# Router and low-rank projection with the weights as stationary side, the first batch's part ahead of the second batch's turning

### What does this kernel compute?

```python
x = x + _L1_attn_ref(_layernorm(x), ...)          # selective scan, 1024 channels x 16 states
x = x + _L1_ffn_ref(_layernorm(x), ...)           # below

def _L1_ffn_ref(x, base_w, base_b, A, B, router_w):     # R = 64, E = 16 experts, TOP_K = 2
    base_out = jnp.einsum('bsi,oi->bso', x, base_w) + base_b
    res_hidden = jnp.einsum('bsi,ri->bsr', x, A)
    logits = jnp.einsum('bsi,ei->bse', x, router_w)
    probs = jax.nn.softmax(logits, axis=-1)
    topw, topi = jax.lax.top_k(probs, TOP_K)
    topw = topw / (jnp.sum(topw, axis=-1, keepdims=True) + 1e-06)
    combine = jnp.sum(jax.nn.one_hot(topi, num_experts) * topw[..., None], axis=-2)
    delta = jnp.einsum('bse,bsr,eor->bso', combine, res_hidden, B)
    return base_out + delta * SCALING
```

### What was edited?

The 80 weights become the stationary side: four matmuls of 512 tokens give the low-rank values and logits of a whole batch, with the 80 features on the partitions. ScalarE copies them to LGT, TensorE turns them back in four pieces of 128 tokens, and ScalarE copies these to LG, one copy for each batch. The first batch's product is issued ahead of the turning of the second batch's tiles. Of the base products, the first now stands between the two batches' turnings back, and three more follow before the first turning of Z, where one did; the loop over the tiles issues the other four from its third step on.

```diff
--- before.py
+++ after.py
@@ -321,6 +321,7 @@
         R8 = at(o, 4 * NT).rearrange("p (q i) -> p q i", q=4); o += 4 * NT
         Z = at(o, 2 * NE * RR).rearrange("p (k e r) -> p k e r", k=2, e=NE)
         ZF = at(o, 2 * NE * RR).rearrange("p (k c n) -> p k c n", k=2, c=8); o += 2 * NE * RR
+        LGT = at(o, NB * S, LC).rearrange("p (b t) -> p b t", b=NB)
         ZT = at(o, 2 * NE * RR).rearrange("p (k c n) -> p k c n", k=2, c=8); o += 2 * NE * RR
         assert o <= R0 + 24576
 
@@ -354,6 +355,7 @@
             sem(n) for n in ("dbp_done", "da_done", "dbu_done", "scan_done", "g_done", "ysum", "y_done"))
         abs_done = sem("abs_done")
         wo_ps, x_scan = sem("wo_ps"), sem("x_scan")
+        lgt_ps, lgt_ev = sem("lgt_ps"), sem("lgt_ev")
         lg_ps, lg_ev, lg_sub, lg_exp, route_done, z_done, z_tr, z_ev, out_ps, out_done, st_out = (
             sem(n) for n in ("lg_ps", "lg_ev", "lg_sub", "lg_exp", "route_done", "z_done", "z_tr", "z_ev", "out_ps",
                              "out_done", "st_out"))
@@ -918,7 +920,7 @@
             dve.wait_ge(bias_done, 1)
             r8 = lambda q: R8[:, q, :]
             rb = lambda a, n: a.unsqueeze(2).broadcast_to([P, NT, n])
-            dve.wait_ge(lg_ev, NT)
+            dve.wait_ge(lg_ev, NB)
             own.step(V.tensor_reduce(r8(0), LG[:, :, RR:LC], AXX, ALU.max))
             own.wait()
             V.tensor_tensor(PB, LG[:, :, RR:LC], rb(r8(0), NE), ALU.subtract).then_inc(lg_sub, 1)
@@ -1349,10 +1351,14 @@
                     diagonal(k + 1)
             silu_gate(NK - 1)
 
-            evac_ln(3)
-            for i in range(NT):
-                act.wait_ge(lg_ps, i + 1)
-                A.activation(LG[:, i, :], bank(4 + i % 2)[:, 0:LC], ACT.Copy).then_inc(lg_ev, 1)
+            for b in range(NB):
+                evac_ln(3, range(TS_ * b, TS_ * b + TS_))
+                act.wait_ge(lgt_ps, b + 1)
+                A.activation(LGT[:, b, :], bank(4 + b)[0:LC], ACT.Copy).then_inc(lgt_ev, 1)
+            for b in range(NB):
+                act.wait_ge(lg_ps, b + 1)
+                A.activation(LG[:, TS_ * b:TS_ * b + TS_, :], bank(2 + b)[:, 0:TS_ * LC].rearrange("p (t n) -> p t n", t=TS_),
+                             ACT.Copy).then_inc(lg_ev, 1)
             act.wait_ge(lg_sub, 1)
             A.activation(PB, PB, ACT.Exp).then_inc(lg_exp, 1)
             for i in range(NT):
@@ -1687,16 +1693,27 @@
                 out_scan(1, i, c, bank(2 + i), c == WO_REST[0], c == WO_REST[-1])
 
 
-            transpose_ln(3, range(2, NT))
+            def logits(b):
+
+                pe.wait_ge(ln_ev, 3 * NT + TS_ * (b + 1))
+                for c in range(EC):
+                    mm = T.matmul(bank(4 + b)[0:LC], LA[:, c, :], XNT[:, c, b * S:b * S + S], start=(c == 0), stop=(c == EC - 1))
+                mm.then_inc(lgt_ps, 1)
+
+            def turn_logits(b):
+
+                pe.wait_ge(lgt_ev, b + 1)
+                for t in range(TS_):
+                    mm = T.transpose(bank(2 + b)[:, LC * t:LC * t + LC], LGT[:, b, t * P:t * P + P], ident[0:LC, 0:LC])
+                mm.then_inc(lg_ps, 1)
+
+            transpose_ln(3, range(2, TS_))
             pe.wait_ge(x_scan, NADD)
             pe.wait_ge(ld_moe, 64)
-            pe.wait_ge(ln_ev, 4 * NT)
-            for i in range(NT):
-                if i >= 2:
-                    pe.wait_ge(lg_ev, i - 1)
-                for c in range(EC):
-                    mm = T.matmul(bank(4 + i % 2)[:, 0:LC], XNT[:, c, i * P:i * P + P], LA[:, c, :], start=(c == 0), stop=(c == EC - 1))
-                mm.then_inc(lg_ps, 1)
+            logits(0)
+            transpose_ln(3, range(TS_, NT))
+            logits(1)
+            turn_logits(0)
             out_bank = lambda i: bank((0, 1, 6, 7)[i % 4])
 
             def base(i):
@@ -1707,8 +1724,10 @@
                     T.matmul(out_bank(i), XNT[:, c, i * P:i * P + P], BW[:, c, :], start=(c == 0), stop=False)
 
             base(0)
-            base(1)
-            pe.wait_ge(lg_ev, NT)
+            turn_logits(1)
+            for i in range(1, TS_):
+                base(i)
+            pe.wait_ge(lg_ev, NB)
             for i in range(NT + 1):
                 if i < NT:
                     pe.wait_ge(z_done, i + 1)
@@ -1722,7 +1741,7 @@
                     for c in range(8):
                         mm = T.matmul(out_bank(i - 1), ZT[:, (i - 1) % 2, c, :], BF[:, c, :], start=False, stop=(c == 7))
                     mm.then_inc(out_ps, 1)
-                if i + 2 < NT:
+                if 2 <= i < NT - 2:
                     base(i + 2)
 
 # ---- launch: one core; weights laid out with the contraction first ----
```

### Where does the old version spend its time?

One profiled execution on the slowest core, in us unless ns is written; L12 is line 12 of the kernel. 1 busy time (PEld: TensorE's weight loads), 2 busy tenths in 40 slices (PEclk: granted clock), 3 DMA queues, 4 the chain that ended last, 5 costly groups with the idle time before them and its releaser, 6 DMA issues. The chain is left out here.

```text
span 1337.3 us, 12176 instructions
## 1 busy us (share of the span) xinstructions
PE 1154.6 (86%) x3736; PEld 497.9 (37%) x3736; DVE 1115.0 (83%) x1284; ACT 796.6 (60%) x991; POOL 582.7 (44%) x454
## 2 busy tenths in 40 slices
PE   6869888888668798898889988889988989998998
PEld 3423333332233343343334332333333333346443
DVE  6877888887699999999867798999999999994311
ACT  1047888888698878898512567566655665551100
POOL 0265566664200000000000188998999997980000
PEclk9958999999888999998899999999999999997999
DMA  7000000000001000011000600100161020110000
GB/s 274 1 1 1 2 2 2 1 2 2 16 0 32 26 22 13 0 56 22 1 18 0 254 8 9 41 9 16 52 216 40 16 102 8 39 45 1 9 24 32
DMA packets 30993, 47.26 MB, mean 35 GB/s; under 512 B 8369, under 2 KB 16817, under 8 KB 30673
## 3 DMA queue, kind: packets, MB, share of 16 engines
q1 hardware_dynamic: 30928, 46.47, 10.2%
HBM read 44.10 MB, written 2.23 MB: 35 GB/s over the span
## 5 line engine op out<-in xcount | busy, mean ns | idle before, releaser
L1087 POOL TENSOR_TENSOR arena<-arena 128x1024 f32<-128x1024 f32 x128 | 300.2, 2359 | 44.2 <-DVE arena L864 43.2
L864 DVE TENSOR_TENSOR_SCAN arena<-psum,arena 128x1024 f32<-128x1024 f32 x128 | 290.2, 2278 | 2.4 <-POOL arena L1074 2.4
L1621 PE MATMUL psum<-arena 128*128 128x512 f32 x512 | 253.6, 610 | 16.5 <-POOL arena L1087 15.9
L1309 ACT ACTIVATE psum<-arena 128x512 f32<-128x512 f32 (+1 forms) x256 | 166.3, 682 | 155.1 <-DVE arena L864 154.2
L1175 ACT ACTIVATE arena<-arena 128x1024 f32<-128x1024 f32 (+2 forms) x210 | 224.0, 1107 | 50.3 <-DVE arena L708 37.5
L708 DVE SCALAR_TENSOR_TENSOR arena<-arena 128x1024 f32<-128x1024 f32 (+2 forms) x182 | 207.2, 1190 | 0.0
L639 DVE TENSOR_REDUCE arena<-psum 128x1 f32<-128x512 f32 x256 | 169.8, 685 | 41.5 <-PE psum L1417 39.1
L1531 PE MATMUL psum<-arena 128*128 128x512 f32 (+1 forms) x352 | 166.4, 634 | 15.9 <-ACT arena L1210 15.9
L980 POOL TENSOR_TENSOR arena<-arena 128x4 f32<-128x4 f32 x8 | 8.7, 1086 | 377.3 <-DVE arena L532 377.3
L1621 PEld LDWEIGHTS psum<-arena 128*128 128x128 f32 x512 | 95.6, 194 | 158.5 <-issue 107.2
L1126 ACT ACTIVATE arena<-psum 128x1024 f32<-128x1024 f32 x128 | 126.1, 1022 | 39.1 <-PE psum L1435 39.0
(11 more groups left out here) (151 smaller groups left out, 1549.6 us busy)
## 6 DMA issues: line engine op xcount, KB each, us to landing
arena<-rows SPq DMA_DIRECT2D x32, 512.0 KB, 7.5
arena<-w SPq DMA_DIRECT2D x20, 256.0 KB, 3.0
arena<-w_in SPq DMA_DIRECT2D x16, 256.0 KB, 2.8
arena<-w_out SPq DMA_DIRECT2D x4, 1024.0 KB, 5.6
arena<-w SPq DMA_DIRECT2D x1, 2752.0 KB, 18.3
arena<-x SPq DMA_DIRECT2D x2, 1024.0 KB, 9.0
arena<-arena SPq DMA_DIRECT2D x128, 1.0 KB, 1.7
arena<-w_in SPq DMA_DIRECT2D x1, 2048.0 KB, 8.4
```

The lines of the kernel that those rows point to most:

```text
L864: V.tensor_tensor_scan(HF_[:, q % HN, :], bank(2 + 2 * (q % 2), 2), db.rearrange("p n t -> p (n t)"), 0.0, ALU.mult, ALU.add).then_inc(sca ...
L1087: G_.tensor_tensor(G[q % GN], HF_[:, q % HN, :], CR[:, 2 * p:2 * p + 2, :].rearrange("p n t -> p (n t)"), ALU.mult)\
L1309: A.activation(psum[:, at_ + h:at_ + S], D[k % 2][:, h:S], ACT.Exp, scale=AC[:, NS * (k % DC) + n:NS * (k % DC) + n + 1]).then_inc(da_done, 1)
L1621: mm = T.matmul(bank(YS), ident, G[q % GN][:, h * S:h * S + S], start=False, stop=(p == PER - 1 and h == 1))
```

### What were the times without the change?

| | |
|---|---|
| time, median of 3 | 1341.72 us (1336.39 to 1342.23) |
| profiled execution, its own time | 1339.05 us |
| its span in the profile | 1337.3 us, 12176 instructions |
| TensorE matmuls busy | 1154.6 us (86%) |
| DVE busy | 1115.0 us (83%) |
| ScalarE busy | 796.6 us (60%) |
| GpSimd busy | 582.7 us (44%) |
| mean granted TensorE clock | 0.943 |

### What happened to the run time?

Change in run time: -0.7%.

The kernel takes 1332.57 us (median) after the change, 9.2 us less than the 1341.77 us of the kernel before in the same comparison; the ratio is 0.993, 95% interval 0.9918 to 0.9941, that is 7.9 to 11.0 us. The profiled execution took 1331.91 us, with a span of 1330.1 us and a mean granted clock of 0.946 (before 0.943).

The account below looks back on a forecast made before the run. The prediction took TensorE to bound the kernel around the change, with DVE's layer norm ahead of it. Gains of 6.8 and 6.9 us, 13.7 less 3.7 given back, made 10 us: 1331.5 us, between 1326.5 and 1337.

Parts of the forecast that it names:

- Idle time and clock: Before the second batch's turning: the first batch's product fills TensorE's 4.57 us of idle time, so the clock stays full.
- 64 narrow records against 16 wide ones: Router and projection on TensorE: 64 records of 80 columns, 13.92 us at clock 0.50, become 16 of 512, 3.4 us per batch.
- Two more base tiles ahead of the routing's end, 6.9 us: Ahead of the first turning of Z: three base tiles in front, so two more, 6.9 us, are already done.
- The first turning of Z: On TensorE after the routing: its start moves from 1247.5 to 1240.7, 6.8 us earlier.
- TensorE's wait for DVE's addition and scaling behind the first low-rank product: No base tile stands there any more: 3.7 us given back, with lowered clock and the wait for a copy.
- The rival that ends slower: Clock falls at second batch's turning, stays down through logits and four base tiles (34 us); near 1349 us; slower 0.04.

### Why was the prediction right in its time, and left open whose gain it is?

**The main cause.** The change makes the kernel 9.2 us faster because the first batch's part of the router and low-rank projection runs in a stretch in which TensorE had nothing to do. That hides half of the projection, and it keeps TensorE's granted clock at 1.00. With this placement alone, weights and tokens on their old sides and the base tiles in their old order, the kernel took 1332.21 us, ratio 0.993 (0.9903 to 0.9957); with the whole change 1332.57 us, ratio 0.993. The new side alone (weights stationary) took 1343.93 us, ratio 1.0014 (0.9992 to 1.0037): no gain. With the side undone (tokens stationary again) and both changes of order kept the kernel took 1332.61 us: no loss that the runs can tell. The early place is not the only way to most of the gain, though: the new side and the new order of the base tiles together, with both products behind the second batch's turning, took 1336.54 us, 5.7 us less than before, ratio 0.995 (0.9934 to 0.9966). There the clock fell in the turning but came back within the wide products, which took 7.83 us instead of 13.92. So the parts stand in for each other, and their gains do not add up.

**Idle time and clock: right.** The prediction let the early product fill TensorE's 4.57 us of idle time and took the clock to stay full for that reason. The idle time is 0.83 us after, and the clock is 1.00 through the second batch's turning and both products, where it was 0.50. That the filling is what keeps the clock was tried by itself: the kernel before, with the first batch's product added there and its result unused, took 1336.11 us against 1342.23 of the kernel before beside it, ratio 0.9964 (0.9946 to 0.9982), though TensorE had more to do. Its 64 narrow records took 7.4 us instead of 13.92. Call the tail the time from DVE's statistics of the second batch to TensorE's last matmul. The placement alone shortens it by 11.6 us (119.1 to 107.5 us), the unused product by 8.1. So 8.1 us are the clock and what follows from it (1.7 of them in front of the last tile, of which more below); the other 3.5 are the first batch's work itself, which hides in the idle time (it took 3.8 us there).

**64 narrow records against 16 wide ones: a price left out.** The prediction set the 13.92 us of the old projection, at half the clock, against 3.4 us for each batch of the new one at the full clock, and did not ask what the old records would take at the full clock. At the full clock the same records took 3.77 and 3.80 us, 7.6 in all; the wide form takes 3.63 and 3.66 us and another 0.3 us for each turning back. So at the same clock the side brings nothing on TensorE. Four times more records cost no more time, as each is shorter: 0.118 us with 128 columns loaded and 80 streamed, against 0.45 us with 80 loaded and 512 streamed (3.63 us for eight). In the narrow form's stretches TensorE and its weight load are both busy all the time (3.00 of 3.00 us each); in the first wide product the load is busy for 1.12 of TensorE's 3.20 us. That the load bounds the narrow form is argued from this and was not tried. The Trainium skill, "TensorE: Matmul & The Clock Gate", says in its Part 2 that the load's time goes with the columns of the stationary side. The trace agrees only in part: at the full clock a load of 80 columns took 0.149 us and one of 128 columns 0.190 us in the products, but one of 128 columns in the turnings took 0.141 us.

**Two more base tiles ahead of the routing's end, 6.9 us: right as a term, but it repays a debt of the new form.** The terms came out close. The first turning of Z moved 6.6 us towards the start of the tail (predicted 6.8), with two more base tiles done by then. TensorE's wait for DVE's addition and scaling behind the first low-rank product, with the clock that fell in it, cost 3.8 us (1.88 us of waiting, 0.3 in the turning, 1.6 in the product; predicted 3.7 with the wait for a copy). But these tiles are needed only because the wide form, with a base product between its two turnings back, hands the routing its logits later: 16.1 us into the tail, against 12.0 with the old side in the same early place. How much of these 4.1 us is that base product (3.5 us) was not tried. With the new side and the base tiles in their old order TensorE waited 6.12 us for the routing, the tail was 114.7 us and the kernel took 1337.99 us. With the old side it waited 2.5 us, and the new base order changed nothing (tails of 107.5 and 107.7 us, 1332.21 and 1332.61 us).

**Not foreseen.** In front of the last tile TensorE waits as before, but this time the clock did not fall in the profiled execution, and its turning and the last two products took 14.8 us instead of 16.5: 1.7 us gained. That this belongs to the change is not shown: in the eight traces the clock fell behind this wait in three kernels (before, with the base order undone, and with the side alone) and not in the other five. The terms then give 6.6 + 6.9 - 3.8 - 0.2 (a wait for ScalarE's copy) + 1.7 = 11.2 us, against 11.0 us measured in the tail, or 9.5 us without the 1.7. The medians moved 9.2 us, and their interval ends at 11.0; whether the difference is this chance of one execution, or some of it is lost ahead of the tail, where the profiled executions differ by several us from one to the next, stays open.

**The rival that ends slower**, the clock falling at the second batch's turning in spite of the filling and staying down, did not come about. Where the first batch's product was put back behind the turning the clock did fall there (0.50, with TensorE idle 4.77 us ahead of it), but came back about 2 us into the wide products.

### What carries over to other kernels?

When a stretch looks expensive, read its granted clock before its instruction count: here half the price of a projection was the clock, lost in an idle gap in front of it, and moving needed work into that gap brought as much as the whole change with a new formulation in it. Undo each part of a combined change, and try it alone: a part whose removal costs 5 us (the base tiles' order) can be worth nothing without another part (the new side) that made it necessary. And a reformulation that saves some 6 us on one engine (13.92 to 7.8 us with the side alone) saves nothing where the next engine's chain, here the routing on DVE, then ends last.

### What did the runs show of the hardware?

Narrow f32 records (128 columns loaded, 80 streamed) kept the granted clock at 1.00 when they started at it (7.4 us of them on end, in the kernel before with the unused product added). When they started at 0.50 it stayed there: TensorE was busy with them for 13.92 us, and the clock rose only 4 to 5 us into the wide base tiles behind them, as the window of the kernel before shows (these tiles start at 1238.14).

```profile
1242.00:1243.00 1.00, 1.00 (x3) 0.47 (x2) 0.90 (x8) 0.00 (x0) 0.00 (x0) 0.71 0.00 0
```

In the two kernels in which the wide products began at 0.50 it was back about 2 us into them; with the base order undone it took about 4 us of a base tile of the same 512 columns (5.50 us instead of 3.44). So what brings the clock back, and when, is not settled by these runs.

The same wait of 1.9 us for DVE cost the clock in some places and not in others. Behind the first low-rank product it fell in the kernel after (8.48 us for the next product instead of 6.87) and with the side undone (8.56), not with the early place undone (6.87). In front of the last tile it fell in three kernels of eight (before 14.63 us for the last two products, after 13.75). The Trainium skill, "TensorE: Matmul & The Clock Gate", says in its Part 1 that the monitor's window runs freely and so its transitions shift from run to run. That would fit, but no run here shows where the windows lie.
